# Two dense and two gathered token tiles a stage in plain fp32, with the branch laid beside the up projection

## The chip, the cores and the metric

The kernel runs on the 8 cores of one Trainium2 chip (two dies of four cores). Each core takes 512 of the 4096 tokens, so there is no traffic between cores. The metric is the device time in microseconds of the slowest core.

## The reference

The input is 8 sequences of 512 tokens with 512 features. Three sublayers follow each other, each with a layer norm ahead of it and a residual around it: a product-key feed-forward net, a low-rank branch with a butterfly, and the same feed-forward net again with the same weights.

```python
x = x + 0.5 * ffn(layernorm(x))
x = x + attn(layernorm(x))
x = x + 0.5 * ffn(layernorm(x))

def attn(u):                       # rank 64, butterfly of 6 levels of 2x2 factors
    state = apply_butterfly(u @ W_b_rank @ W_b_state, A_factors)
    return state @ W_c_rank @ W_c_model + D_vec * u

def ffn(x):                        # 4 heads, 128 keys a side, top 8, 4096 experts
    q = (x @ Wq).reshape(b, t, H, 2, DK)
    sim1, sim2 = q1 . keys[:, :, 0], q2 . keys[:, :, 1]
    s1, i1 = top_k(sim1, 8); s2, i2 = top_k(sim2, 8)
    all_scores, all_indices = s1 + s2, i1 * 128 + i2          # 64 of each a head
    final_scores, pk = top_k(all_scores, 8); idx = all_indices[pk]
    hidden = silu(x . e_down[idx]) * relu(final_scores)        # 32 picks a token
    return sum(hidden * e_up[idx])
```

An index past 4095 reads the last expert, so all picks with i1 of 32 or more fall together on expert 4095.

## The kernel before

A core has four tiles of 128 tokens. A **stage** is one feed-forward net; there are two, with the low-rank branch between them. In a stage a tile is worked in one of two ways.

A **dense** tile (three of the four, tiles 1 to 3) is multiplied with all 4096 experts. The down loop goes over 32 blocks of 128 experts: `down(s, i)` makes the hidden values of block i, ScalarE applies silu (`silu`), and they are multiplied with a gate matrix that is zero but for the token's picks. The gates come in batches of 8 token groups from one-hot products on TensorE (`gates`, L1036), for which VectorE makes one-hots (L796 to L807) and ScalarE places values (`place_values`, L543); there are four batches a tile. The up loop then goes over the same 32 blocks (`up(s, u, d)`) and sums into one PSUM bank per tile.

A **gathered** tile (tile 0) fetches only its picks' rows. GpSimd issues an indirect DMA per pick (`gather`, L406; rows past the table are skipped), VectorE forms x . e_down (`project`, L820), ScalarE applies silu and the weight (`pick_hidden`, L550 and L553), and VectorE adds the scaled e_up row (`add`, L836). There are 33 picks a stage, the first of them the last expert for all clamped indices. At first the sum lies in SBUF (`acc`), from pick `DOWN_PICKS` on in PSUM (`acc_p`, a bank of `B`). A ring of `NROW` = 5 row slots lies between gather and add.

Precision: each dense product is made of three fp32r matmuls over a high and a low part of both operands:

```python
for k, (a, b) in enumerate(((H, H), (H, L), (L, H))):
    ins = pe.matmul(out, lhs(a), rhs(b), start=first and k == 0, stop=last and k == 2)
```

Nearly all TensorE work has therefore the line L988. ScalarE casts the high part of every weight block (`weights_high`, L505), GpSimd or VectorE subtracts for the low part (`weights_low`, L385 and L866), and the hidden values are split likewise (`hidden_high` L582, `hidden_low` L392 and L849). `raw` holds two pairs of blocks as they come from HBM, `w` six split blocks. Half of the low parts are stored to HBM in the first stage and read again in the second (`lows`).

Searching a tile means queries (TensorE), scores (TensorE), the best 8 of 128 keys a side on VectorE (`best_values` L697, `best_places` L706, in two halves of two heads each), and `merge`, ten short dependent VectorE steps (L733 to L776) that give the indices and weights.

Each engine's order is written out by hand, with semaphores between. Between the stages the order on TensorE is: the end of up(0), for each tile a transpose, `branch_rank`, `branch_diagonal`, `branch_out`, then a second transpose, the queries of two pairs of tiles, the scores, and only then the down loop of the second stage. On VectorE the searches and merges of the first tiles stand there too.

## Time and profile before

| | |
|---|---|
| median of 3 runs | 446.13 us (445.9 to 453.21) |
| span of the profiled execution, core 2, the slowest of 8 | 447.3 us |
| spans of the 8 cores | 437.5 to 447.3 us |
| TensorE matmul, busy | 389.0 us (87%) |
| VectorE, busy | 355.3 us (79%) |
| GpSimd, busy | 245.7 us (55%) |
| ScalarE, busy | 228.4 us (51%) |
| mean granted TensorE clock of core 2 | 0.969 |

The profile is of one execution; its span is 1.2 us above the median. PE is TensorE, PEld its weight loads, DVE VectorE, ACT ScalarE, POOL GpSimd and SP the queue of the plain DMAs. A granted clock of 1.00 is the upper level, 2.4 GHz; half of it is 1.2 GHz.

### The profile page before, as it was taken

Reading aid. Unit: us, or ns where it says so; the run is one execution under the profiler, and the core shown is the slowest. Engines: PE = TensorE matmul, PEld = TensorE weight load, DVE = VectorE, ACT = ScalarE, POOL = GpSimd, SP = SyncE. Lnnn points to the kernel's source line nnn. Section 1 sums busy time; section 2 is a strip of 40 time slices with the busy share of each in tenths; the row PEclk is TensorE's granted clock in tenths of the full one; section 3 lists DMA queues with packets and bytes.
Section 4 is the critical chain, followed back from the end, with each engine's and each line's share of the span. In section 5 each row is a group of like instructions: output and inputs, shape, how many; then the busy total and the mean of one; then the engine's idle time right before and its main releaser. Section 6 shows DMA issues by size and latency. Waiting matters only on the chain.

```text
span 447.3 us, 8563 instructions; the slowest of 8 cores (437.5 to 447.3 us)
## 1 busy us (share of the span) xinstructions
PE 389.0 (87%) x2173; PEld 345.1 (77%) x2173; DVE 355.3 (79%) x840; ACT 228.4 (51%) x573; POOL 245.7 (55%) x244
## 2 busy tenths in 40 slices
PE   5798739879898979899869999799999996989887
PEld 5798639879888857667757889799999994767765
DVE  2699946998476989999874589848756598899995
ACT  2333327557646555656622313567776655565561
POOL 3827996486855679889521100001415155989872
PEclk9899959989998999999989999989999999999999
DMA  7407554576444435455360122715544432434542
GB/s 187 135 1 202 177 151 132 134 221 215 126 155 124 130 117 153 147 166 189 132 228 8 48 96 73 249 58 188 194 153 144 151 114 96 128 123 138 171 148 95
DMA packets 30065, 62.59 MB, mean 140 GB/s; under 512 B 9707, under 2 KB 10347, under 8 KB 30016
## 3 DMA queue, kind: packets, MB, share of 16 engines
q1 hardware_dynamic: 20512, 54.05, 37.8%
q0 software_dynamic: 9504, 7.98, 6.7%
q8 instruction: 19, 0.31, 0.3%
q14 instruction: 30, 0.25, 0.2%
HBM read 79.21 MB, written 9.44 MB: 198 GB/s over the span
## 4 chain that ended last, share of the span: by engine, by line
PE 39%; DVE 17%; issue 15%; DMA 12%; ACT 8%; POOL 7%; DVEq 0%; ACTq 0%; SPq 0%; POOLq 0%
PE B L988 22%; PE O L1036 8%; DMA rows<-experts,idx 6%; PE O L988 5%; DMA raw<-weights 4%; DVE w L866 4%; DVE rows L820 3%; DVE B L836 3%; ACT w L505 3%; POOL hs L392 3%; ACT hot L543 3%; DMA hid<-query_weights 2%; POOL w L385 2%; DVE gated L802 1%; PE O L1100 1%
## 5 line engine op out<-in xcount | busy, mean ns | idle before, releaser
L988 PE MATMUL O<-w,hs 128*128 128x512 f32 x576 | 138.8, 395 | 16.7 <-POOL hs L392 9.3
L988 PEld LDWEIGHTS O<-w,hs 128*128 128x128 f32 x576 | 105.6, 188 | 48.6 <-issue 27.4
L988 PE MATMUL B<-xT,w 128*128 128x384 f32 x768 | 141.2, 340 | 0.0
L988 PEld LDWEIGHTS B<-xT,w 128*128 128x128 f32 x768 | 133.9, 190 | 0.1
L406 POOL DMA_INDIRECT rows<-experts,idx x64 | 79.3, 1239 | 60.2 <-DVE share L766 37.2
L505 ACT CAST w<-raw 128x512 fp32r<-128x512 f32 x128 | 78.3, 616 | 26.2 <-DMA raw<-weights 17.9
L385 POOL TENSOR_TENSOR w<-raw,w 128x512 fp32r<-128x512 f32 x36 | 49.2, 1378 | 49.8 <-ACT w L505 49.4
L1036 PE MATMUL O<-hot 128*128 128x128 f32 x384 | 53.8, 300 | 22.9 <-ACT hot L543 19.1
L1036 PEld LDWEIGHTS O<-hot 128*128 128x128 f32 x384 | 51.0, 212 | 26.8 <-issue 26.8
L392 POOL TENSOR_TENSOR hs<-hid,hs 128x384 fp32r<-128x384 f32 x56 | 59.7, 1069 | 14.2 <-ACT hs L582 13.0
L866 DVE TENSOR_TENSOR w<-raw,w 128x512 fp32r<-128x512 f32 x60 | 60.6, 1011 | 2.5 <-ACT w L505 2.5
L543 ACT COPY hot<-gated 32x256 f32<-32x256 f32 x96 | 38.7, 403 | 17.1 <-DVE gated L802 16.2
L858 DVE TENSOR_TENSOR hid<-hid,O 128x288 f32<-128x288 f32 (+2 forms) x24 | 16.3, 680 | 36.9 <-ACT hid L563 29.1
L550 ACT ACTIVATE hval<-hval 128x1 f32<-128x1 f32 x66 | 13.4, 203 | 57.4 <-DVE rows L820 55.2
L443 POOL TENSOR_TENSOR hid<-hid,tmp 128x128 f32<-128x128 f32 (+1 forms) x28 | 20.6, 757 | 36.9 <-ACT hid L533 33.6
L820 DVE SCALAR_TENSOR_TENSOR rows<-rows,B 128x512 f32<-128x512 f32 x50 | 33.8, 677 | 3.3 <-DMA rows<-experts,idx 3.3
L836 DVE SCALAR_TENSOR_TENSOR B<-rows,hval,B 128x512 f32<-128x512 f32 x48 | 35.7, 743 | 0.0
L582 ACT CAST hs<-hid 128x384 fp32r<-128x384 f32 x64 | 32.0, 503 | 0.2 <-issue 0.2
L807 DVE TENSOR_TENSOR hot<-iota,pick 128x1024 f32<-128x1024 f32 x24 | 31.1, 1295 | 0.0
L836 DVE SCALAR_TENSOR_TENSOR acc<-rows,hval,acc 128x512 f32<-128x512 f32 x14 | 21.2, 1511 | 12.4 <-ACT hval L553 12.4
L988 PE MATMUL B<-xT,wq 128*128 128x256 f32 x192 | 25.5, 293 | 6.2 <-DVE xT L681 6.2
L988 PEld LDWEIGHTS B<-xT,wq 128*128 128x128 f32 x192 | 24.6, 201 | 7.4 <-issue 7.4
(99 smaller groups left out, 407.4 us busy)
## 6 DMA issues: line engine op xcount, KB each, us to landing
raw<-weights SPq DMA_DIRECT2D x64, 512.0 KB
lows<-w SPq DMA_DIRECT2D x16, 512.0 KB, 5.2
w<-lows SPq DMA_DIRECT2D x16, 512.0 KB, 5.3
xres<-x SPq DMA_DIRECT2D x4, 256.0 KB, 5.6
hid<-query_weights SPq DMA_DIRECT2D x2, 512.0 KB, 7.8
rows<-last_expert POOLq DMA_DIRECT2D x2, 512.0 KB
rows<-experts,idx POOLq DMA_INDIRECT x64
y<-xres SPq DMA_DIRECT2D x4, 256.0 KB, 2.1
```

Source lines behind the costliest of these rows:

```text
L385: pool.tensor_tensor(slot[:, L, :], raw[:, n // 2 % NR, n % 2, :], slot[:, H, :].bitcast(F32), ALU.subtract).then_inc(split_pool, 1)
L392: pool.tensor_tensor(slot[:, L, :], hid[:, u, :], slot[:, H, :].bitcast(F32), ALU.subtract).then_inc(hid_low_pool, 1)
L406: pool.indirect_dma_start(slot, None, experts_d, bass.IndirectOffsetOnAxis(ap=idx[:, k - 1:k], axis=0), bounds_check=last_expert, oob_is_e ...
L505: act.copy(w[:, n % NW, H, :], raw[:, p % NR, n % 2, :]).then_inc(w_high, 1)
L543: ins = act.copy(hot1[rows_of, n % 2, q, :, :], gated1[rows_of, n % 2, :, :])
L582: act.copy(hs[:, u % NH, H, :], hid[:, u, :]).then_inc(hid_high, 1)
L807: dve.tensor_tensor(hot2[:, n % 2, :, :], iota2[:].unsqueeze(1).to_broadcast([P, GB, P]), picks[:, 1, :].unsqueeze(2).to_broadcast([P, GB, ...
L820: dve.scalar_tensor_tensor(out=down_row, in0=down_row, scalar=1.0, in1=xs_row, op0=ALU.mult, op1=ALU.mult, accum_out=hval[:, 0, k:k + 1]). ...
L836: dve.scalar_tensor_tensor(out=sum_out, in0=up_row, scalar=hval[:, 2, k:k + 1], in1=sum_in, op0=ALU.mult, op1=ALU.add).then_inc(added, 1)
L866: dve.tensor_tensor(slot[:, L, :], raw[:, n // 2 % NR, n % 2, :], slot[:, H, :].bitcast(F32), ALU.subtract).then_inc(split_dve, 1)
L988: ins = pe.matmul(out, lhs(a), rhs(b), start=first and k == 0, stop=last and k == 2)
L1036: ins = pe.matmul(out[:, g, :], hot2[:, n % 2, g, :], hot1[:, n % 2, :, g, :], start=True, stop=True)
```

## The change

It gives up the split in high and low parts. All matmuls are plain fp32, on the tensors as they come from HBM; `raw`, `hs`, `lows`, the casts and the subtractions are gone, and `w` has 8 slots of a pair of blocks that the DMAs fill directly. Two tiles a stage are dense and two gathered: in the first stage tiles 0 and 1 are gathered and 2 and 3 dense, in the second the other way round. A loop step of the down loop is now a **duo**, two blocks, and there are 16. There are 8 gate batches a stage instead of 12, and 66 picks instead of 33, with a ring of 10 row slots. The products of a pick go to a buffer of their own (`products`), x and the running sum of a gathered tile are both in PSUM banks (`X_BANK`, `SUM_BANK`); a few picks (6 in the first up loop, 4 in the second stage) are scaled by ScalarE and added by GpSimd (`POOL_ADDS`). `GROUPS` says how many picks each duo has beside it: 29 in the first stage, 28 in the second, the rest beside the up loop. The one-hot of the blocks is made once a tile for all 32 groups (`blocks_hot`), and GpSimd makes the gated values (`values`).

Tiles 0 and 1 are finished as soon as their picks are summed. Their branch, second layer norm, queries and scores stand inside the first up loop (`EARLY_AT`, `TAKE_DVE`), and they are the dense tiles of the second stage. Tiles 2 and 3, dense in the first stage, have their branch and search inside the second down loop (`NEXT_AT`, `SEARCH_AT`) and their gathers start at its duo 8 (`FETCH_AT`).

```diff
+TILES = [(0, 1, 2, 3), (2, 3, 0, 1)]
+ND = 2
+DT = ND * P
+SEARCH = [(0, 2, 3, 1), (2, 3, 0, 1)]
...
+DUOS = STEPS // 2
+NWP = 8
+NROW = 10
...
+GATES_AT = [[2, 4, 6, 7, 9, 11, 12, 13], [0, 1, 3, 5, 7, 9, 10, 12]]
...
+GROUPS = [[0, 0, 5, 1, 0, 1, 3, 3, 4, 3, 1, 2, 0, 1, 4, 1], [0, 0, 0, 0, 0, 0, 0, 6, 2, 4, 3, 4, 0, 4, 0, 5]]
+FETCH_AT = [1, 8]
+LAG = 2
+
+POOL_ADDS = [(1, 5), (22, 12)]
...
+EARLY_AT = [(7, 10, 10, 15, 16, 22), (25, 26, 26, 29, 31, 31)]
+
+TAKE_DVE = (35, 38, 48, 51)
...
+        w = sb("w", [P, NWP, 2, D])
+        rows = sb("rows", [P, NROW, 2 * D])
...
-                if STEPS <= p - NR < STEPS + STEPS // 2:
-                    sp.wait_ge(w_high, 2 * (p - NR) + 2)
-                elif p >= NR:
-                    sp.wait_ge(*low_done(2 * (p - NR)))
-                    sp.wait_ge(*low_done(2 * (p - NR) + 1))
-                sp.dma_start(raw[:, p % NR, :, :], weights_d[p % STEPS].rearrange("p (j d) -> p j d", j=2)).then_inc(raw_in[p % NR], 16)
-
...
-            def keep_low(p):
-
-                sp.dma_start(lows_d[p], slots(p)).then_inc(stored[p % (NW // 2)], 16)
-
-            def low_again(p):
-
-                q = p - NW // 2
-                sp.wait_ge(used, 2 * q + 2)
-                sp.wait_ge(*kept(2 * (p - STEPS)))
-                sp.dma_start(slots(p), lows_d[p - STEPS]).then_inc(low_in[p % (NW // 2)], 16)
...
+                if p >= NWP:
+                    sp.wait_ge(used, p - NWP + 1)
+                sp.dma_start(w[:, p % NWP, :, :], weights_d[p % STEPS].rearrange("p (j d) -> p j d", j=2)).then_inc(w_in[p % NWP], 16)
...
-            def weights_low(n):
-
-                pool.wait_ge(w_high, n + 1)
-                if NW <= n < STEPS + NW:
-                    pool.wait_ge(*kept(n - NW))
-                slot = w[:, n % NW, :, :]
-                pool.tensor_tensor(slot[:, L, :], raw[:, n // 2 % NR, n % 2, :], slot[:, H, :].bitcast(F32),
-                                   ALU.subtract).then_inc(split_pool, 1)
-
-            def hidden_low(s, u):
-
-                pool.wait_ge(hid_high, s * STEPS + u + 1)
-                slot = hs[:, u % NH, :, :]
-                pool.tensor_tensor(slot[:, L, :], hid[:, u, :], slot[:, H, :].bitcast(F32), ALU.subtract).then_inc(hid_low_pool, 1)
-
             last_expert = pool.to_reg(E - 1)
 
+            def row_add(s, k):
+
+                if not pool_adds(s, k):
+                    return
+                n = s * ALL_PICKS + k
+                t = TILES[s][k // PICKS]
+                pool.wait_ge(scaled, rows_scaled(n))
+                if rows_scaled(n) > 1:
+                    pool.wait_ge(added_pool, rows_scaled(n) - 1)
+                pool.tensor_tensor(xres[:, t, :], xres[:, t, :], rows[:, n % NROW, D:2 * D], ALU.add).then_inc(added_pool, 1)
+
...
-            def weights_high(n):
-
-                p = n // 2
-                act.wait_ge(raw_in[p % NR], 16 * (p // NR + 1))
-                if n >= NW:
-                    act.wait_ge(used, n - NW + 1)
-                act.copy(w[:, n % NW, H, :], raw[:, p % NR, n % 2, :]).then_inc(w_high, 1)
...
-            def hidden_high(s, u):
-
...
+                if j == 0:
+                    dve.wait_ge(xs_up, 2 * s + g + 1)
+                if n >= 2:
+                    dve.wait_ge(projected, n - 1)
+                dve.scalar_tensor_tensor(out=products[:, n % 2, :], in0=rows[:, n % NROW, 0:D], scalar=1.0, in1=K[:, X_BANK[g], :],
+                                         op0=ALU.mult, op1=ALU.mult, accum_out=hval[:, 0, k:k + 1]).then_inc(projected, 1)
...
-                up_row = rows[:, n % NROW, D:2 * D]
-                if k == 0:
-                    dve.tensor_scalar(acc[:], up_row, hval[:, 2, k:k + 1], None, ALU.mult).then_inc(added, 1)
+                if k == first_of_dve(s, g):
+                    dve.tensor_scalar(total, row, hval[:, 2, k:k + 1], None, ALU.mult).then_inc(added_dve, 1)
                 else:
-                    dve.wait_ge(added, n)
-                    if k == DOWN_PICKS:
-                        dve.wait_ge(silu_done, (s + 1) * STEPS)
-                    sum_in = acc[:] if k <= DOWN_PICKS else acc_p
-                    sum_out = acc[:] if k < DOWN_PICKS else acc_p
-                    dve.scalar_tensor_tensor(out=sum_out, in0=up_row, scalar=hval[:, 2, k:k + 1], in1=sum_in,
-                                             op0=ALU.mult, op1=ALU.add).then_inc(added, 1)
+                    dve.wait_ge(added_dve, row_added(n)[1] - 1)
+                    dve.scalar_tensor_tensor(out=total, in0=row, scalar=hval[:, 2, k:k + 1], in1=total,
+                                             op0=ALU.mult, op1=ALU.add).then_inc(added_dve, 1)
...
-            def weights_low(n):
-
-                dve.wait_ge(w_high, n + 1)
-                if n < STEPS + NW:
-                    dve.wait_ge(*kept(n - NW))
-                slot = w[:, n % NW, :, :]
-                dve.tensor_tensor(slot[:, L, :], raw[:, n // 2 % NR, n % 2, :], slot[:, H, :].bitcast(F32),
-                                  ALU.subtract).then_inc(split_dve, 1)
...
-            def three(out, lhs, rhs, first, last):
-
-                for k, (a, b) in enumerate(((H, H), (H, L), (L, H))):
-                    ins = pe.matmul(out, lhs(a), rhs(b), start=first and k == 0, stop=last and k == 2)
-                return ins
...
-                n = s * ITEMS + i
-                pe.wait_ge(*low_done(n))
-                if s:
-                    pe.wait_ge(w_high, n + 1)
-                if i >= 4:
-                    pe.wait_ge(silu_done, s * STEPS + i - 3)
-                else:
-                    pe.wait_ge(q_low, (s + 1) * QUERIES)
-                for c in range(KC):
-                    ins = three(B[:, i % 4, 0:DT], lambda a: w[:, n % NW, a, c * P:c * P + P],
-                                lambda b: xT[:, b, c, P:], c == 0, c == KC - 1)
+                duo_w = weights_at(s * STEPS + i)
+                if i >= 2:
+                    pe.wait_ge(silu_done, s * DUOS + i - 1)
+                for b in range(2):
+                    for c in range(KC):
+                        ins = pe.matmul(down_out(i)[:, b, :], duo_w[:, b, c * P:c * P + P], xT[:, c, DT:], start=c == 0, stop=c == KC - 1)
                 ins.then_inc(used, 1)
 
             def up(s, u, d):
 
-                n = s * ITEMS + STEPS + u
-                if d == 0:
-                    pe.wait_ge(*low_done(n))
-                    if s:
-                        pe.wait_ge(w_high, n + 1)
-                    pe.wait_ge(*hidden_low_done(s, u))
-                ins = three(O[:, d, :], lambda a: hs[:, u % NH, a, d * P:d * P + P],
-                            lambda b: w[:, n % NW, b, :], u == 0, u == STEPS - 1)
-                if d == ND - 1:
+                duo_w = weights_at(s * STEPS + DUOS + u // 2)
+                if gated_first(s, u // 2):
+                    pe.wait_ge(*gated(s, u // 2))
+                ins = pe.matmul(K[:, OUT_BANK[d], :], hid[:, u, d * P:d * P + P], duo_w[:, u % 2, :], start=u == 0, stop=u == STEPS - 1)
```

TensorE, the place between the stages. `ident` lines are transposes, L1100, L1108 and L1113 the branch, `wq` the queries, `keys` the scores, L1036 the gates. Before, from the end of the first up loop to the first gates of the second stage (the counts are of matmuls):

```order
L988 MATMUL O<-w,hs 128x512 x120
L1091 MATMUL B<-ident,xs 128x128 x4
L988 MATMUL O<-w,hs 128x512 x6
L1100 MATMUL O<-hid 64x128 x4
L1108 MATMUL B<-hid 128x128 x4
L1091 MATMUL B<-ident,hid 128x128 x4
L1113 MATMUL B<-M,hid 128x512
```

and the last of them:

```order
L1007 MATMUL B<-ident,hid 128x128 x4
L988 MATMUL O<-keys,hs 128x256 x12
L988 MATMUL B<-xT,wq 128x256 x24
L988 MATMUL O<-keys,hs 128x256 x12
L988 MATMUL B<-xT,wq 128x256 x24
L988 MATMUL O<-keys,hs 128x256 x24
L988 MATMUL B<-xT,w 128x384 x96
L1036 MATMUL O<-hot 128x128 x8
```

Now, with L1012 the up projection, L1037, L1044, L1050 and L1052 the branch, L963 the queries, L970 the scores, L989 the gates and L1004 the down projection:

```order
L1012 MATMUL K<-w,hid 128x512 x2
L1044 MATMUL K<-uT,wb 64x128 x4
L1050 MATMUL K<-diag,uT 128x128 x4
L1052 MATMUL K<-M,zT 128x512
L1012 MATMUL K<-w,hid 128x512 x6
L945 MATMUL K<-ident,xs 128x128 x4
L1012 MATMUL K<-w,hid 128x512 x2
L963 MATMUL K<-xT,wq 128x128 x16
L970 MATMUL K<-keys,qT 128x256 x4
L1012 MATMUL K<-w,hid 128x512 x4
L989 MATMUL K<-hot 128x128 x8
L1004 MATMUL K<-xT,w 128x256 x8
```

The branch, queries and scores of a tile stood in one block without other matmuls; now up matmuls stand between them, and the last up matmul is followed by gates and down.

VectorE, the up loop of the first stage. Before (L820 project, L836 add, L866 the low part of a weight block, L849 of a hidden one):

```order
L836 SCALAR_TENSOR_TENSOR B<-rows,hval,B 128x512
L820 SCALAR_TENSOR_TENSOR rows,hval<-rows,B 128x512
L866 TENSOR_TENSOR w<-raw,w 128x512
L836 SCALAR_TENSOR_TENSOR B<-rows,hval,B 128x512
L849 TENSOR_TENSOR hs<-hid,hs 128x384
L820 SCALAR_TENSOR_TENSOR rows,hval<-rows,B 128x512
L866 TENSOR_TENSOR w<-raw,w 128x512
```

Now (L775 project, L787 the first add of a tile and L790 the others, L812 the residual, L646 to L650 the statistics and L657 the layer norm):

```order
L775 SCALAR_TENSOR_TENSOR products,hval<-rows,K 128x512
L790 SCALAR_TENSOR_TENSOR K<-rows,hval,K 128x512
L775 SCALAR_TENSOR_TENSOR products,hval<-rows,K 128x512
L787 TENSOR_SCALAR K<-rows,hval 128x512
L812 TENSOR_TENSOR xres<-K,xres 128x512
L646 BN_STATS stat<-xres 128x6
L648 BN_AGGR stat<-stat 128x2
L650 TENSOR_SCALAR stat<-stat 128x1
L775 SCALAR_TENSOR_TENSOR products,hval<-rows,K 128x512
L790 SCALAR_TENSOR_TENSOR K<-rows,hval,K 128x512
L775 SCALAR_TENSOR_TENSOR products,hval<-rows,K 128x512 x2
L790 SCALAR_TENSOR_TENSOR K<-rows,hval,K 128x512
```

The subtractions are gone and picks follow each other directly; what stood behind the last up matmul stands between picks.

## Rows read from the trace of the kernel before

**Rows 1.** The page: span, and busy time of TensorE and VectorE.
```profile
span 447.3 us, 8563 instructions; the slowest of 8 cores (437.5 to 447.3 us)
...
PE 389.0 (87%) x2173; PEld 345.1 (77%) x2173; DVE 355.3 (79%) x840; ACT 228.4 (51%) x573; POOL 245.7 (55%) x244
```

**Rows 2.** Windows, core 2: start, down, up, between, down, up, end.
```profile
core 2: us, PE busy (x) PEld busy (x) DVE busy (x) ACT busy (x) POOL busy (x), PEclk, DMA share, GB/s
0.00:35.90 35.90, 26.49 (x193) 25.96 (x194) 22.62 (x80) 10.69 (x16) 18.50 (x23) 0.95 0.40 102
35.90:149.80 113.90, 95.73 (x578) 93.34 (x577) 89.05 (x207) 61.02 (x149) 81.04 (x86) 0.93 0.54 166
149.80:229.80 80.00, 71.27 (x299) 53.47 (x297) 74.68 (x131) 44.25 (x124) 59.94 (x54) 1.00 0.50 156
229.80:270.40 40.60, 35.43 (x246) 30.32 (x246) 27.40 (x96) 10.59 (x24) 4.42 (x8) 0.96 0.20 67
270.40:366.20 95.80, 91.08 (x578) 89.45 (x577) 68.20 (x207) 60.22 (x147) 22.64 (x25) 0.98 0.47 152
366.20:444.10 77.90, 68.98 (x289) 52.53 (x287) 72.63 (x124) 41.66 (x117) 59.11 (x52) 1.00 0.40 125
444.10:447.30 3.20, 0.02 (x1) 0.00 (x0) 0.69 (x1) 0.00 (x0) 0.00 (x0) 0.97 0.43 164
```

**Rows 3.** Chain that ended last: start us, us, what (count of instructions).
```profile
55.39 4.21 DMA raw<-weights
63.03 3.75 PE O L1036 x16
...
103.48 1.78 PE O L1036 x16
105.26 4.16 PE B L988 x24
...
170.55 4.11 DMA rows<-experts,idx
...
239.93 1.05 PE B L1113 x2
...
431.62 12.52 PE O L988 x54
```

**Rows 4.** Rows of picks: duration ns min/median/max, first and last start us.
```profile
L406 POOL DMA_INDIRECT rows<-experts,idx x64: 993/1278/2009, 87.1 to 430.0; - x64
...
L836 DVE SCALAR_TENSOR_TENSOR B<-rows,hval,B x48: 739/743/751, 167.1 to 438.9; 128x512 f32<-128x512 f32 x48
...
L836 DVE SCALAR_TENSOR_TENSOR acc<-rows,hval,acc x14: 741/1818/2275, 130.1 to 377.1; 128x512 f32<-128x512 f32 x14
```

**Rows 5.** VectorE, timeline of the second up loop: add, project, low part, add.
```profile
406.56 0.74 DVE L836 SCALAR_TENSOR_TENSOR B<-rows,hval,B 128x512 f32<-128x512 f32 x1
407.22 0.68 DVE L820 SCALAR_TENSOR_TENSOR rows<-rows,B 128x512 f32<-128x512 f32 x1
...
407.83 1.31 DVE L866 TENSOR_TENSOR w<-raw,w 128x512 fp32r<-128x512 f32 x1
409.06 0.74 DVE L836 SCALAR_TENSOR_TENSOR B<-rows,hval,B 128x512 f32<-128x512 f32 x1
```

**Rows 6.** VectorE, timeline: the first two halves of a search.
```profile
24.05 0.88 DVE L697 MAX8 v<-O 128x8 f32<-128x128 f32 x4
...
26.34 0.87 DVE L697 MAX8 v<-O 128x8 f32<-128x128 f32 x4
```

**Rows 7.** Groups of merge steps: count, busy us, mean ns, idle before.
```profile
L753 DVE TENSOR_TENSOR s<-s,i 128x256 bf16<-128x256 bf16 x16 | 9.0, 603 | 0.0
...
L737 DVE MAX8 f<-s 128x8 f32<-128x64 f32 x32 | 4.7, 208 | 0.0
```

**Rows 8.** The one-hot over 128 columns on VectorE, durations.
```profile
L807 DVE TENSOR_TENSOR hot<-iota,pick x24: 1177/1216/2472, 51.9 to 351.7; 128x1024 f32<-128x1024 f32 x24
```

**Rows 9.** End of the program, timeline: output DMAs.
```profile
440.48 4.85 SPq L361 DMA_DIRECT2D y<-xres  x4
```

1216 lines of the change are left out of this document (613 added, 603 removed).

## The prediction

> **What bounds the kernel now.** I read the page first: TensorE is busy for 389.0 of 447.3 us, VectorE for 355.3 [rows 1]. Neither is a bound of the whole, so the next view is the windows by stretch [rows 2]; the reader is to see there which engine is full in which stretch. In the start (35.9 us) nothing is. In the first down loop (113.9 us) TensorE has 95.7 us, part of them at the lower clock: the chain of waits shows its matmuls behind the DMA of a block of weights (4.21 us) and then a first batch of gates of 3.75 us, where a later one takes 1.78 [rows 3]. With two raw slots and a cast and a subtraction behind each, the weights come late there. In the up loops (80.0 and 77.9 us) TensorE has 71.3 and 69.0, VectorE 74.7 and 72.6: both are nearly full. Between the stages lie 40.6 us in which no work on experts is done. The second down loop (95.8 us) has TensorE at 91.1: it is the bound.
>
> **TensorE's new work.** The trace has plain fp32 in the gates: 8 matmuls of 128 columns in 1.78 us, 0.2225 us each [rows 3]. I take this as the price per 128 columns. The bound above is the branch's 512-column product, 1.05 us or 0.2625 per 128 columns, with a handoff in it [rows 3]. The bound below: the fp32r matmuls take 12.52/54 = 0.232 us for 512 columns, 0.058 per 128 [rows 3], so that plain fp32 costs 3.8 times as much; if a fixed part of some 0.01 us a matmul is in it, wide ones come to 0.21 per 128 columns (3.6 us less a loop). I take the row nearest in kind, back-to-back fp32, unchanged. A down loop has 32 blocks of 4 matmuls of 256 columns, 256 units: 57.0 us. An up loop has 64 matmuls of 512 columns, 256 units: 57.0 us. Before, a down loop cost 32 x 2.08 = 66.6 us (24 matmuls in 4.16) and an up loop 288 x 0.232 = 66.8 [rows 3]. Gates: 8 x 1.78 = 14.2 us a stage instead of 21.4. A tile's branch and search: two sets of transposes 0.6 each, rank and diagonal 1.0 each, the last product 1.05 [rows 3], 16 query matmuls 3.56, scores 8 units 1.78: 9.6 us (the transposes, the rank and the diagonal are my estimates, 4 matmuls of 128 columns each at 0.15 to 0.25).
>
> **VectorE's new work.** In the second up loop an add starts 0.66 us before the projection, and the projection 0.61 us before the next instruction [rows 5]: a pick costs 1.27 us. There are 132 picks instead of 66: 168 us. The sum stays in PSUM throughout, where an add takes 0.743 us in 48 of 48 cases; the adds to `acc` in SBUF, median 1.818 [rows 4], are gone. Gone as well are 60 subtractions of about 1.2 us [rows 5] and the other splits. A search is two halves of 2.3 and 2.1 us [rows 6], 4.4 us; a merge is about 5.5 us: six groups of rows between 9.0 and 4.7 us for 8 merges, 37.3 in all, make 4.7, and small steps and their waits the rest [rows 7]. A one-hot is 1.14 us from start to start, 1.216 in duration [rows 8].
>
> At one place a rule speaks against the change. The rows: adds with two SBUF operands vary from 0.74 to 2.3 us, those into PSUM by 0.012 us [rows 4], and the one-hot, with both inputs in SBUF, reaches 2.472 instead of 1.2 [rows 8]. The Trainium skill, SBUF — State Buffer, "Who interferes with whom", says that such a VectorE instruction and a GpSimd instruction that reads SBUF lock each other out for a whole instruction. GpSimd now also makes the gated values, gates of 512 columns and 10 row adds, and by that rule one-hots and gates on VectorE wait for it. The trace agrees in kind. The price, from the rows alone, is up to 1.3 us for each VectorE instruction with two SBUF operands that meets one of GpSimd's; the picks, whose sums are in PSUM, lose nothing.
>
> **The sum, stretch by stretch.** I followed the written order of the engines with these prices.
>
> Start to first down: the queries of tile 0 need the query weights, whose DMAs stand second and third, as before; its queries, scores, the queries of tiles 2 and 3 (7.1 us) and their scores end at about 29.3 us (before 35.9).
>
> First down loop: TensorE has 57.0 + 14.2 + 6.0 (tile 1's transposes, queries, scores) = 77.2 us. VectorE has one-hots 9, gate products 4.6 (estimated by their columns), two searches and merges 19.8, 29 picks 36.8: 70 us. Each is waited for by the other. The first gates wait for search and merge of tiles 0 and 2 on VectorE, which end at about 40 us, when TensorE has done two duos and stood 4 us; that batch costs 1.8 more at the lower clock, as in [rows 3]. Later TensorE stands about 5 us: for tile 3's merge, for the last gates (VectorE has picks and a search ahead of the gate products), and for the state matrix. 77.2 + 4 + 1.8 + 5 = 88.0 (before 113.9). Gone is the wait for split weights: 8 slots of a pair take 7.1 us a pair of duos, the DMA of a pair 4.2 [rows 3].
>
> First up loop: 57.0 + 2 x 9.6 = 76.2, and 1.3 us of waits: 77.5 (before 80.0). VectorE has 37 picks, 6 of whose adds GpSimd makes (43 us), and 5 us of tile 0's residual and norms: it has tile 1 ready about 51 us into the loop, where TensorE comes to it at 54. The cover is thin: each 3 us that VectorE is later here come on the path. Behind that the last 12.4 us of up matmuls cover tile 1's chain, and VectorE's search and merge of tile 0 end with TensorE.
>
> Between the stages: the two dense tiles' residual adds, 1.3 us (before 40.6).
>
> Second down loop: 57.0 + 14.2 + 19.2 = 90.4 of TensorE, plus 5.6 us of waits (the first gate product waits for the first silu, the branches of tiles 2 and 3 for VectorE): 96.0 (before 95.8). The smaller experts' work is paid back by two tiles' branch and search.
>
> Second up loop: TensorE 57.0, but VectorE enters about 11 us late, with 38 picks left: 48.3 us, less two adds by GpSimd, plus what is queued: 59.7 (before 77.9). GpSimd needs 1.28 us and a gap of 0.16 per gather [rows 4], about the pace of VectorE; ten slots against a landing of 4.11 us [rows 3] hide it.
>
> End: three residual adds and the output DMAs, whose last takes 2 to 3 us [rows 2, 9]: 5.5.
>
> 29.3 + 88.0 + 77.5 + 1.3 + 96.0 + 59.7 + 5.5 = 357.3 us. I add 9 us for what such a walk leaves out: 16 rounds of gates with about 0.3 us of handoffs each (5), and two more falls of the clock at 1.8 (4). That is 366 on the slowest core's span of 447.3; the median stands 1.2 lower: **365 us**, 18% less than 446.13. Two per cent, 9 us, is about what a measurement tells from no change.
>
> **Rivals.**
> Lock: if VectorE's one-hots and gates lose 1.3 us at most of their 15 places a stage, 20 us in all land where VectorE leads: 385. For it the 2.472 [rows 8], against it that GpSimd has no more subtractions and that the median one-hot is 1.216. Chance 0.12. The Trainium skill's section on who interferes with whom (SBUF — State Buffer) would have it so.
>
> Turns: in the down loops the two engines wait for each other at each duo, since ScalarE takes silu, gate copies and picks in one order and there are two banks for down results instead of four. If VectorE's 70 and 84 us stretch TensorE's loops by another fifth of their shorter side, 25 us come on: 390. For it: before, TensorE stood 18 us in the first down loop [rows 2]. Chance 0.12.
>
> Wide fp32 at the upper bound: 0.2625 per 128 columns adds 0.04 x 1024 = 41 us, less some that VectorE hides: 400. Chance 0.06.
>
> Picks stay at the pace of before: an add follows the next at 2.50 us [rows 5]. If this is the gather's pace and not that of the subtraction between, 75 picks beside the up loops cost 1.23 more each, less 22 of slack: 366 + 70 = 436, within two per cent of now or a little faster. Against: [rows 5] show the subtraction filling the gap. Chance 0.03.
>
> Slower: the picks' instructions are held by GpSimd as the SBUF adds are, since GpSimd now issues twice the gathers. At 1.818 instead of 0.743 us [rows 4] 132 picks cost 142 us more, 499 with the slack taken off. It decides from 0.7 us a pick on (366 + 92 = 458). Against: 48 PSUM adds beside gathers, none over 0.751. Chance 0.03.
>
> That the matmuls don't get cheaper at all would need 0.26 us per 128 columns in both loops (66.7/256), which is the upper bound.
>
> **How the numbers follow.** The walk 0.62 (350 to 378), lock 0.12, turns 0.12, wide fp32 0.06, pace 0.03, slower 0.03, and 0.02 below 350. From 348 to 398 lie the walk, lock, turns and a part of the fourth, above 0.8. Faster by over 2%: all but slower and half of the pace's case and a rest, 0.95; within 2%: 0.02; slower: 0.03.
>
> **What would show it.** Down matmuls at 0.445 us and up at 0.89 us in rows of 8 and 64; duos without a wait for weights; the start of down at about 29, of up at 117, of the second stage's gates at 196, of the last up loop at 292 us; a pick at 1.27 us in the last loop; TensorE about 330 us busy. It would be wrong if up matmuls cost 1.0 us, if GpSimd's gathers stand before picks ("waits for rows"), or if gates wait for gate products at most duos.

## The result, and the profile after

The changed kernel takes **414.54 us** (median of 5 runs, 411.37 to 435.17) against 446.13 us for the kernel before: 0.927 of it, 95% interval 0.922 to 0.932. The forecast was 365 us with a range of 348 to 398. The direction is right, the time is 50 us off and outside the range. Medians here are over all executions of a kernel, while ratios and their intervals leave out those in which a die shows a lower clock and a longer time, so a ratio can differ a little from the quotient of two medians.

The page of the changed kernel (core 3, to be held against [rows 1]) already shows two of three differences from the forecast: TensorE is busy for 363 us where 330 were forecast, and the granted clock (PEclk, tenths, 40 slices) stands at 8 for long stretches. The profiled execution is one of the longer ones (435.17 us), because of its cores 0 to 3; where a core is not named below I read core 6, whose die took 400.4 to 402.6 us.

```profile
span 433.6 us, 6466 instructions; the slowest of 8 cores (400.4 to 433.6 us)
...
PE 363.3 (84%) x1457; PEld 259.5 (60%) x1457; DVE 307.0 (71%) x869; ACT 141.1 (33%) x436; POOL 211.8 (49%) x240
...
PEclk9988688688878788888899999998569999999955
```

The windows of core 6, in the stretches of [rows 2] (start, down, up, between, down, up, end):

```profile
0.00:31.50 31.50, 21.92 (x120) 19.58 (x121) 19.39 (x70) 6.35 (x12) 16.49 (x33) 1.00 0.73 218
31.50:133.00 101.50, 93.12 (x434) 80.61 (x432) 83.29 (x247) 41.85 (x126) 63.51 (x72) 0.82 0.50 132
133.00:223.50 90.50, 89.34 (x260) 46.64 (x260) 67.24 (x177) 27.33 (x93) 40.99 (x42) 0.82 0.52 141
223.50:224.70 1.20, 0.03 (x1) 0.00 (x0) 0.98 (x4) 0.00 (x0) 0.60 (x2) 1.00 0.09 34
224.70:329.20 104.50, 95.18 (x516) 83.51 (x516) 75.63 (x238) 42.75 (x115) 52.75 (x56) 0.92 0.36 106
329.20:396.70 67.50, 67.45 (x128) 28.38 (x128) 57.32 (x135) 23.34 (x90) 38.36 (x38) 0.81 0.45 125
396.70:400.80 4.10, 0.03 (x1) 0.00 (x0) 1.38 (x2) 0.00 (x0) 0.00 (x0) 0.67 0.42 158
```

The column behind the busy times is the granted clock: 0.82, 0.82, 0.92, 0.81. In [rows 2] it lay between 0.93 and 1.00. At 0.81 the last loop's 128 up matmul instructions (64 matmuls) fill its stretch: 67.45 of 67.50 us.

The price of the matmuls, from the chain that ended last (start us, us, what; each fp32 matmul is two instructions, so x16 is a block pair of 8). First core 6 at 0.81 and, ahead of it, the first gates at half clock as in [rows 3]:

```profile
45.78 3.75 PE K L989 x16
49.53 7.93 PE K L1004 x32
...
77.00 4.20 PE K L1004 x16
...
329.25 67.49 PE K L1012 x128
```

and the same chain of a run at full clock (experiment 1 below, core 6):

```profile
85.12 3.46 PE K L1004 x16
88.58 1.78 PE K L989 x16
```

3.46/8 is 0.433 us a down matmul at full clock (forecast 0.445) and 4.20/8 = 0.525 at 0.81; an up matmul takes 67.49/64 = 1.055 at 0.81, and 55.2/64 = 0.862 in windows at full clock (forecast 0.89). The prices of plain fp32 were right for the clock that they assumed.

A pick costs VectorE what was forecast, 1.27 us from start to start, but GpSimd needs 1.30 us for each gather. VectorE and GpSimd in the last loop of core 6 (start us, us):

```profile
340.61 0.68 DVE L775 SCALAR_TENSOR_TENSOR products<-rows,K 128x512 f32<-128x512 f32 x1
...
341.88 0.68 DVE L775 SCALAR_TENSOR_TENSOR products<-rows,K 128x512 f32<-128x512 f32 x1
```
```profile
340.41 1.00 POOL L380 DMA_INDIRECT rows<-experts,idx  x1 [0.30 <-issue]
341.72 1.00 POOL L380 DMA_INDIRECT rows<-experts,idx  x1 [0.30 <-issue]
```

The third difference is on one die only. On core 3 TensorE makes matmuls of one tile's queries one at a time, with idle time that has no releaser ("issue"), and ScalarE and VectorE stand likewise:

```profile
295.76 1.39 PE L963 MATMUL K<-xT,wq 128*128 128x128 f32 x11
298.29 0.27 PE L963 MATMUL K<-xT,wq 128*128 128x128 f32 x1 [1.13 <-issue]
301.45 0.37 PE L963 MATMUL K<-xT,wq 128*128 128x128 f32 x1 [2.90 <-issue]
```
```profile
ACT hid L511 <- remote: 18.2, 2, 12.1
ACT hval L529 <- issue: 17.5, 15, 3.7
PE K L963 <- issue: 15.6, 10, 2.9
DVE K L790 <- issue: 8.1, 5, 2.5
```

The same 32 matmul instructions take 3.74 us in one go on core 6. Summed over the rows of that view with the releaser "issue" or "remote", cores 0 to 3 stand 38 to 56 us on ScalarE, 11 to 23 on VectorE and 5 to 18 on TensorE; cores 4 to 7 under 1 us on each. In the kernel before every core has under 3. I call this **the standing**, and the die without it the quiet die.

### The profile page after: what moved, and what is told of

Read it like the earlier page. It is cut to its first block, busy times and chain, and to the rows that moved or that the text cites. A ratio compares the mean times of both kernels' runs of the same rounds, so it can differ in the third digit from the quotient of the medians.

```text
span 433.6 us, 6466 instructions; the slowest of 8 cores (400.4 to 433.6 us)
## 1 busy us (share of the span) xinstructions
PE 363.3 (84%) x1457; PEld 259.5 (60%) x1457; DVE 307.0 (71%) x869; ACT 141.1 (33%) x436; POOL 211.8 (49%) x240
## 4 chain that ended last, share of the span: by engine, by line
PE 54%; DVE 18%; issue 15%; ACT 5%; another core or an unknown queue 4%; DVEq 3%; POOL 1%; DMA 1%; ACTq 0%; POOLq 0%
PE K L1004 17%; PE K L1012 15%; PE K L963 6%; DVE K L790 6%; PE K L989 6%; DVE products L775 3%; PE K L970 2%; PE K L952 2%; DVE i L671 2%; ACT hot L521 1%; DVE v L666 1%; PE K L1052 1%; PE K L1056 1%; PE K L1050 1%
## 5 line engine op out<-in xcount | busy, mean ns | idle before, releaser
L380 POOL DMA_INDIRECT rows<-experts,idx x128 | 130.7, 1021 | 73.4 <-DVE K L790 34.3
L1004 PE MATMUL K<-xT,w 128*128 128x256 f32 x512 | 131.3, 419 | 0.0
L1012 PE MATMUL K<-w,hid 128*128 128x512 f32 x256 | 123.6, 643 | 2.2 <-issue 2.2
L1004 PEld LDWEIGHTS K<-xT,w 128*128 128x128 f32 x512 | 107.5, 213 | 18.2 <-issue 1.1
L790 DVE SCALAR_TENSOR_TENSOR K<-rows,hval,K 128x512 f32<-128x512 f32 x118 | 88.7, 752 | 25.3 <-ACT hval L533 13.0
L775 DVE SCALAR_TENSOR_TENSOR products<-rows,K 128x512 f32<-128x512 f32 x132 | 86.5, 680 | 12.6 <-issue 5.9
L1012 PEld LDWEIGHTS K<-w,hid 128*128 128x128 f32 x256 | 51.7, 205 | 68.3 <-issue 68.2
L529 ACT ACTIVATE hval<-hval 128x1 f32<-128x1 f32 x132 | 26.2, 199 | 104.7 <-DVE products L775 80.4
L989 PE MATMUL K<-hot 128*128 128x128 f32 x256 | 38.2, 313 | 13.3 <-ACT hot L521 10.3
L989 PEld LDWEIGHTS K<-hot 128*128 128x128 f32 x256 | 36.9, 225 | 16.9 <-issue 16.3
L533 ACT ACTIVATE hval<-hval,share 128x1 f32<-128x1 f32 x132 | 38.9, 294 | 12.8 <-issue 0.5
L963 PE MATMUL K<-xT,wq 128*128 128x128 f32 x192 | 26.9, 293 | 16.6 <-issue 15.6
L963 PEld LDWEIGHTS K<-xT,wq 128*128 128x128 f32 x192 | 25.1, 206 | 20.0 <-issue 19.9
L970 PE MATMUL K<-keys,qT 128*128 128x256 f32 x64 | 17.1, 419 | 3.3 <-ACT qT L502 2.5
```

Source lines behind the costliest of these rows:

```text
L380: pool.indirect_dma_start(slot, None, experts_d, bass.IndirectOffsetOnAxis(ap=idx[:, g, j - 1:j], axis=0), bounds_check=last_expert, oob_i ...
L529: act.activation(hval[:, 1, k:k + 1], hval[:, 0, k:k + 1], ACT.Silu).then_inc(pick_silu, 1)
L533: act.activation(hval[:, 2, k:k + 1], hval[:, 1, k:k + 1], ACT.Copy, scale=share[:, g, j:j + 1]).then_inc(weighted, 1)
L775: dve.scalar_tensor_tensor(out=products[:, n % 2, :], in0=rows[:, n % NROW, 0:D], scalar=1.0, in1=K[:, X_BANK[g], :], op0=ALU.mult, op1=AL ...
L790: dve.scalar_tensor_tensor(out=total, in0=row, scalar=hval[:, 2, k:k + 1], in1=total, op0=ALU.mult, op1=ALU.add).then_inc(added_dve, 1)
L963: ins = pe.matmul(K[:, at, h * P:h * P + P], wq[:, h // 2, c, h % 2 * P:h % 2 * P + P], xT[:, c, cols], start=c == 0, stop=c == KC - 1)
```

## The experiments

Times are medians of the slowest core. Times of single cores or of the quiet die are those of the profiled execution, unless another is named. The experiments were made in five groups, each on one chip and beside the kernel before, which took 445.8 us (experiments 1 to 4), 446.7 (5, 6, 10, 11), 446.4 (7, 9, 12), 447.5 (8's first two, 13, 14) and 446.9 (8's last two).

### Is it the clock?

**1. Zero weights.** `"weights": np.zeros_like(np.concatenate([down, up]))`

> Edit: the array of dense weights that all DMAs of blocks read holds zeros; the rows gathered for picks keep their values, and every instruction, wait and DMA stays. It leaves out the values of the dense part. Clock theory (the 49 us between forecast and result are mostly TensorE's work at a granted clock of 0.81, which comes only when the multiplied numbers are not zero): no stretch at 0.81 on any core; a down batch of 8 takes 3.46 us everywhere instead of 4.21, the last up loop's matmuls 0.86 instead of 1.065; the undisturbed die's cores, now 400 us, come to 360-372, and the slowest core to 362-385. Rival (structure: handoffs, first waits, VectorE's pace are what the forecast missed, and the clock falls with load whatever the numbers): 0.81 stays, die 1 stays at 395-402, the slowest at 408-415. A second rival (the clock is real but VectorE is the bound behind it): no 0.81, but die 1 at 385-395.

Measured 404.4 us; cores 4 to 7 took 395.7, 388.5, 392.5, 390.5, cores 0 to 3 395.9 to 401.8. Six cores show no 0.81, and their work on TensorE is as forecast (330 us busy on core 6), yet they end at 390 to 402. So the clock explains 8 to 10 us of the quiet die, not 49; my theory falls, and the second rival (something else behind the clock) holds. The first down loop is as long without any 0.81 (101.4 us on core 6, mean clock 0.93 with its falls to half clock) as at 0.82 (101.5). Two cores of the quiet die, 4 and 5, had 0.81 for 152 and 156 us in spite of the zeros.

**2. Two cores of each die with real weights.** `for c in (0, 1, 4, 5): inputs[c]["weights"] = zeros`

> Edit: cores 0, 1, 4 and 5 (two of each die) get zeros as dense weights, the other four the real ones; instructions and DMAs are the same on all. It leaves out the values of the dense part on four cores. If the lower grant is given to a die by what its cores draw together (and two are too few), no core shows 0.81 and cores 2, 3, 6 and 7 with real numbers run at 360-385 us. If each core earns its own grant, cores 2, 3, 6 and 7 stay at 0.81 for about 250 us of their span and at about 400-413 us, while 0, 1, 4, 5 are 360-375. If numbers have no part in it, all stay as they are (399-413).

406.5 us. Real weights on cores 2 and 3: no 0.81. On 6 and 7: 237 and 236 us of it. Zeros on 0 and 1: none; on 4 and 5: 156 us. In this execution the grant went by pairs of cores, neither by die alone nor by numbers alone. In another of the four executions all of cores 4 to 7, two of them with zeros, had a mean clock of 0.82 and took 408 to 410 us, so a whole die can have it as well. What decides it stays open.

Its price is seen in the control of experiment 8: in one execution cores 2 and 3 had a mean clock of 0.861 and took 400.4 and 399.9 us, in another 0.896 and 0.893 and took 391.0 and 391.9. It is **9 us**. The traces show where it falls. The second stage starts at 224.7 us on core 6 of the changed kernel, where 0.81 covers the whole first up loop (55 to 218 us), but at 220.2 on core 0 of the control, where it ends earlier (16 to 176 us), just as on core 6 of experiment 1 without any (220.1). From there to the end core 6, with 0.81 again from 305 us on, takes 176.1 us and core 0 171.0.

The Trainium skill, TensorE: Matmul & The Clock Gate, the note on the peak-current limiter in Part 1, has a clock of 13/16 that takes a whole die once three of its cores run dense matmuls, and that all-zero operands do not bring. The level agrees with our 0.81, and so does its absence on six cores with zero weights in experiment 1. That two cores of a die have it and two have not does not agree, nor that cores 4 and 5 have it with zero weights, and in the zero-weight run of experiment 8 six cores of eight, for 141 to 156 us each (their tokens and gates are not zero); here the measurement decides.

**3. No cold gaps.** Ahead of the first gates 30 matmuls of the identity, ahead of the last gates of stage two 26:

```
+ pe.wait_ge(silu_done, silus)
+ for _ in range(count):
+     pe.matmul(K[:, bank, 0:P], ident[:], ident[:], start=True, stop=True)
```

> Edit: 30 matmuls of the identity (128 columns) on TensorE before the first gates of the first stage and 26 before the last gates of the second, where it waited 7.2 and 6.7 us for VectorE. Theory A (the step from half clock to full clock in the middle of dense work is what brings 0.81): without the falls 0.81 stays away in one or both places; die 1 comes from 400 to 375-390. Theory B (0.81 comes from the dense plain fp32 work itself): 0.81 is as long as before or begins some us earlier; gained are only the batches at half clock, 1.8 to 2 us in each place: die 1 at 394-400, median 406-415. Rival: the fillers come after the wait has ended and cost their own time, 3 to 6 us more, 403-408 on die 1.

413.1 us. On six cores 0.81 stayed away altogether, cores 4 and 5 took 391.7 and 388.4 us; on cores 6 and 7 it came at 17 us, before the fillers. Against the 400.8 us of core 6 the two cores of the quiet die without any 0.81 gain 9 to 12 us. Whether the slowest core, which has the standing, gains is not shown: the four executions took 406.0 to 419.3 us, those of the changed kernel, on another occasion, 411.4 to 435.2. With the fillers the first gates take 2.02 us instead of 3.75, and the first down loop of core 5 97.2 us.

**4. Plain fp32 in the kernel before.** In `three`: `return pe.matmul(out, lhs(H).bitcast(F32), rhs(H).bitcast(F32), start=first, stop=last)`

> Edit in the kernel before: each group of three fp32r matmuls (high-high, high-low, low-high) becomes one plain fp32 matmul of the high parts; splits, stores, waits and DMAs stay. It leaves out the low parts of the products. Per block a down step then costs 4 x 3 x 0.2165 = 2.6 us instead of 2.08 at full clock, an up step 3 x 0.866 = 2.6 instead of 2.09; four loops of 32 are 66 us more, some of which lies in VectorE's time. Clock theory (plain fp32 with real numbers brings 0.81 in any structure): records at 0.81 appear in the dense loops, which never did in the kernel before, and the time is 545-590 us. Rival (0.81 comes from the new schedule, not from the kind of matmul): no 0.81, 490-515 us.

477.2 us (expected without 0.81: 490 to 515), 1.071 of the kernel before (1.067 to 1.074), TensorE 450.8 us busy instead of 389.0, no 0.81 on any core. Plain fp32 with rounded numbers does not bring the grant in that structure (whether the rounding or the structure keeps it away was not tried). It also shows that the type of the matmuls alone costs 31 us with three dense tiles and the splits still made. The gain of the change has to come from its other parts: two dense tiles instead of three, no splits, the branch's place. Of these only the last was measured by itself (experiment 10).

### Which engine?

**5. Half of TensorE's dense work.** `for c in range(2)` in `down`; `K[:, OUT_BANK[d], 0:PAIR]` and 256 weight columns in `up`.

> Edit: a down block sums two of its four chunks, an up matmul makes 256 of its 512 columns; the weights are still loaded whole, the picks are whole. It leaves out half of the dense products. TensorE's dense work falls from 4 x 55.5 to 4 x 27.8 us at full clock, 111 less; VectorE's work is the same (305 us busy, of which 19 in the first 31.5 us). If TensorE sets the pace where the forecast had it (first up, second down, second up loop) nearly all of it goes: 285-315 us. If VectorE and the handoffs do, what stays is 31.5 + 286 of VectorE's work + 25 to 45 of its waits: 342-365. Granted clock: no 0.81, since TensorE is half idle.

398.2 us, quiet die 382.7 to 384.7. There was no 0.81, but many falls to half clock (mean 0.83). 111 us less at full clock bring 16. In the first down loop of core 6 TensorE is busy for 61.8 of 98.0 us and VectorE for 83.7. The theory that TensorE sets the pace is far off, and my estimate for VectorE was 20 to 40 short too.

**6. Short adds.** VectorE's adds take `[:, 0:64]`.

> Edit: VectorE's adds of picks (all but the first two of a tile) take 64 of 512 columns; projections, gathers and TensorE's work are whole. It leaves out most of the gathered sum. An add falls from 0.75 to an estimated 0.2 us, 110 of them, 55-60 us less of VectorE's 305. If VectorE sets the pace behind the clock: die 1 from 400 to 380-390 with the grant of 0.81 where TensorE then leads, the end after TensorE's last matmul 4-6 us on all cores; slowest core 385-398. If TensorE at 0.81 were the bound of die 1: 396-401 there, the slowest 400-410. GpSimd's gather every 1.30 us is the next bound: 38 of them in the last loop are 49 us.

404.9 us, quiet die 397.2 to 398.6. VectorE is 14.7 us lighter in the first up loop, which lasts 90.5 us as before at a clock of 0.83. The first theory (380 to 390) falls; TensorE, busy for 89.4 of these 90.5 us, covers the gain while it has 0.81.

**7. Both.**

> Edit: the half dense products and the short adds together (the two runs before had one of them each). It leaves out half of the dense products and most of the gathered sum. Alone, the lighter TensorE gave 16 us on the undisturbed die (400 to 384) and the lighter VectorE 2 (to 398). If each of the two engines covers the other's gain, both together give far more than 18: 335-352 us on die 1 (VectorE's 384 less its 57). If a third thing (ScalarE's copies, GpSimd's gather every 1.30 us, handoffs) holds both, 370-382.

385.0 us, quiet die 370.8 to 374.7: a third thing holds both. The largest wait of VectorE on core 6 (total, times, longest) names one:

```profile
DVE products L775 <- DMA rows<-experts,idx: 44.2, 46, 3.6
```

The picks wait for rows, and GpSimd issues the gathers. It is not the only one: TensorE waits 25.8 us for ScalarE's copies of gated values, and its clock was lower still (mean 0.77 to 0.80, 0.81 for 121 to 187 us on every core), which was not part of the edit and whose share was not separated. GpSimd was already in the chain without any 0.81 (experiment 1, first up loop, core 6), where its row adds for VectorE stand between its gathers, and tile 1's last rows end the chain:

```profile
167.74 1.00 POOL rows L380
169.04 1.00 POOL rows L380
170.35 1.00 POOL rows L380
171.38 1.29 POOL xres L366
...
181.75 5.72 DMA rows<-experts,idx
```

**8. No adds on GpSimd.** `def pool_adds(s, k): return False`. Run with real and with zero weights, and once more beside the unchanged kernel:

> Edit: GpSimd makes none of its ten row adds (1.28 us each, with a wait for ScalarE's scaling); VectorE adds all picks itself (0.66 us each more). Nothing is left out. If GpSimd's chain of gathers and adds sets the up loops where TensorE does not: cores at full clock in a loop gain 3-6 us there in the first and 1-2 in the second; at 0.81 TensorE is full there (89.3 of 90.5 us) and nothing comes: die 1 398-401, slowest 409-413. If VectorE's pace sets them: 3-6 us worse, slowest 416-420.

> Edit: the same, with zeros as dense weights (leaves out the values of the dense part), so that most cores run at full clock; to be compared with the run with zero weights, where die 1 took 388-396, slowest 404. GpSimd theory: first up loop 86 to 80-82 us, die 1 384-390, slowest 396-401. VectorE theory: die 1 395-400, slowest 406-410.

> Edit: none, the changed kernel again, as the control on one chip for the next run. If the standing is of the kernel and not of one chip, four cores show again 35-60 us of ScalarE without a cause and 405-420 us, the other four none and 399-403; ratio to the kernel before 0.92-0.94.

> Edit: as in the run without GpSimd's adds. On the undisturbed die 386-392, against 399-403 of the control. On the slowest core two theories: the gain of 3-6 us in the loops where GpSimd leads comes there too, and it is 0.98-0.99 of the control; or the tighter gathers bring more standing, and it is 1.00-1.02 of it.

The first two took 423.6 and 425.5 us, on a chip whose cores 4 to 7 have the standing; its quiet die took 387.4 to 388.8 and 389.4 to 390.0. That looks like 12 us off the 400 above, but the control's quiet die took 391 too, so most of it is that 0.81 lasted less long. On the common chip: control 410.2 us (0.918 of before, 0.913 to 0.923), without GpSimd's adds 423.4 (0.936, 0.930 to 0.942). The cores of both, control first:

```profile
core 0: 391.2 us, clock 0.895
...
core 4: 397.0 us, clock 0.895
core 5: 408.4 us, clock 0.879
```
```profile
core 0: 388.8 us, clock 0.894
...
core 4: 407.2 us, clock 0.886
core 5: 418.8 us, clock 0.874
```

On quiet core 0 the run without GpSimd's adds is 2.4 us shorter here, but that is within the scatter: over all executions cores 0 and 1 average 390.0 us with them (387.9 to 392.1) and 389.3 without (386.9 to 393.0). So the adds on GpSimd cost little there, about 1 us, and the gain of 3 to 6 us that I had expected did not come; a likely reason, not tested further, is that VectorE at 1.27 us a pick takes over the lead from GpSimd's 1.30. On the other die their removal costs about 10 us on core 5, whose first up loop grows from 84.6 to 91.6 us.

**9. More adds on GpSimd, picks moved.** First, five picks in VectorE's first wait; then also `POOL_ADDS = [(1, 5), (22, 4)]` and four picks later in the second down loop.

> Edit: the first five gathers are issued before the gated values of the first batch, and their five picks move from the third duo of the first stage to the second, into the 8.0 us in which VectorE stands for the third silu. Nothing is left out. If VectorE's queue is what each later step in the first down loop waits for, 4-6 us come off every core: die 1 394-397, slowest 406-410. If TensorE (at 0.81) covers it, 0-2 us: 398-401 and 410-414.

> Edit: as in the run before, and in the second stage eight adds on GpSimd instead of four, and four picks later in the down loop, so that the last gates come before them. Nothing is left out. VectorE theory: 2-4 us more on the cores whose last loop ends with VectorE (die 0, 15-28 us after TensorE), and TensorE's wait of 6.7 us before the last gates halves on the others: die 1 389-395, slowest 400-407. Rival: GpSimd's adds of 1.28 us delay its gathers, and VectorE waits for rows instead: no better than the run before, or 1-3 us worse.

417.5 and 426.8 us. The first theory is not borne out: with the picks moved the first down loop of core 6 still lasts 101.5 us; its die is at 393 to 396, with 0.81 only from 299 us on. The second is 14 to 21 us worse than that on the quiet die: from the first up loop's end to the second's start core 6 takes 114.3 us instead of 105.7, and VectorE ends 13.5 us behind TensorE. Which of its two edits costs this was not separated.

**10. The branch behind the up loop.** `EARLY_AT` all 31; `TAKE_DVE = (35, 38, 66, 67)`, `TAKE_ACT` all 65, `TAKE_POOL = (42, 65)`.

> Edit: TensorE makes the branches, queries and scores of the two first tiles not within the first up loop but behind all but its last four matmuls, and the other engines' parts stand behind their picks. Nothing is left out. It undoes the overlap with the up projection. Theory: TensorE's 2 x 9.6 us come behind the loop, and with them the chains of VectorE, GpSimd and ScalarE for two tiles, about 2 x 10 us of them (residual, norms, copies, search, merge): first up loop and what follows 25-40 us longer, 437-455 us in all. Rival (VectorE is the bound of the up loop, so that its order changes nothing): under 10 us more, 414-424.

430.1 us (0.963 of before, 0.958 to 0.968); quiet die 416 to 418, 16 us more than in the changed kernel, nearly all in the first up loop (107.2 instead of 90.5 us on core 6). So the overlap brings 16 us, neither 25 to 40 nor under 10. That is close to TensorE's own share of 19 us; little of the other engines' chains comes on top.

### What is the standing?

**11. Plain rows.** `pool.dma_start(slot, last_d)` in place of the gather by index.

> Edit: every gather by index becomes a plain transfer of the same 128 rows of 4 KB from the table of the last expert, issued by GpSimd in the same places. It leaves out the values of the picks. In the kernel after, cores 0 to 3 show 40-56 us of ScalarE, 11-23 of VectorE and 5-18 of TensorE standing with no cause that the trace has; cores 4 to 7 none. Theory: the 128 gathers by index bring it: these stalls go to under 3 us an engine, the cores of die 0 come within 3 us of die 1 and the slowest core, 411-414, to 395-403. Rival: the stalls stay, slowest core 405-414. Besides, GpSimd's 1.03 + 0.30 us a gather becomes about 0.66 + 0.3, and VectorE's 9 us of waits for rows go, some 5 of them on the path.

The standing is gone (at most 1 us an engine on every core), and the dies are alike at 426 to 440. The time rose to 441.6 us, which I had not expected: the gathers skip rows whose index lies beyond the table, plain transfers do not, and the queue moved 69 MB instead of 15 to 20. VectorE waits for rows (core 3):

```profile
DVE products L774 <- DMA rows<-last_expert: 47.4, 46, 2.8
```

**12. All rows real.** `"experts": np.tile(experts, (4, 1))`, bound `4 * E - 1`.

> Edit: the table of experts is laid down four times in a row and the bound of the index raised to its end, so that the indices above 4095, whose rows were skipped before, fetch a row too (with weight zero); the same gathers by index, 3 to 4 times the bytes. Nothing is left out. It asks which part of a gather brings the unexplained standing of ScalarE (40-56 us), VectorE and TensorE on cores 0 to 3. If the skipped rows do, these go as with plain transfers (under 3 us an engine). If the gather by index itself does, they stay (30-60 us of ScalarE) on cores 0 to 3, and 0 on 4 to 7. In either case the queue is as full as with plain transfers, so 425-450 us.

449.6 us. ScalarE stands 27 to 42 us on cores 0 to 3, 0 on the others. So the gather by index brings it, not the skipped rows and not a full queue, which experiment 11 had too (both moved 69 MB).

**13. Paused gathers.** A `pool.memset` of a scratch tile ahead of each, seven weight slots.

> Edit: ahead of each gather GpSimd clears a scratch tile (about 0.95 us), so that gathers leave every 2.3 us or so instead of 1.30, as in the kernel before; the weights have seven slots instead of eight to make room. Nothing is left out. Pace theory for the unexplained standing on cores 0 to 3: ScalarE's falls from 40-56 us to under 10. Presence theory: 128 gathers bring about as much at any pace, 25-50 us. The time itself rises in both, by up to 132 x 1.0 us less what the down loops hide: 450-500.

475.8 us. On cores 4 to 7 ScalarE's standing falls to 4, 18, 11 and 11 us, VectorE's to at most 4, TensorE's to 1 (that die's other kernels on this chip: 41 to 71, 8 to 23, 4 to 20). The largest row left, on core 5:

```profile
ACT hval L536 <- issue: 13.7, 6, 2.7
```

Pace decides most of it, as far as this run separates it: it also has one weight slot less and lasts longer. It fits that the kernel before, whose picks came every 2.50 us [rows 5] and which has half the gathers, had none, and that experiment 8, with nothing between the gathers, has more than its control (ScalarE 40 to 60 us against 33 to 42 on cores 4 to 7).

**14. A version from these findings**: fillers before the first gates, early picks, no adds on GpSimd.

> Edit: the fillers before the first gates only (they kept six of eight cores at 1.0), the five early gathers with their picks in VectorE's first wait, and no adds on GpSimd. Nothing is left out. Theory from the parts: first stage at full clock on most cores (-5 to -8 us), GpSimd's adds gone (-3 to -5), early picks (0 to -3): die 1 384-392, slowest 398-406, 0.89-0.91 of the kernel before. Rival: the fillers start late because of the picks' silus ahead of them, and a pair of cores keeps 0.81 anyway: slowest 408-414.

422.3 us (0.942 of before, 0.935 to 0.948). The fillers did not keep the clock (0.81 began at 16 to 17 us on every core), the quiet die is at 391 to 400, the other at 408 to 421. No version that computes the whole result was shown to beat the changed kernel; the fillers alone (experiment 3, 413.1 us) come near it but were not run beside it.

## Why the prediction was wrong

Stretches in us; core 0 of the control is quiet and has 0.81 in the first stage only (16 to 176 us), core 6 above has it in both, core 5 of the control has the standing:

| | start | down | up | between | down | up | end | sum |
|---|---|---|---|---|---|---|---|---|
| forecast | 29.3 | 88.0 | 77.5 | 1.3 | 96.0 | 59.7 | 5.5 | 357.3 (+9) |
| control, core 0 | 34.5 | 101.0 | 83.5 | 1.2 | 100.1 | 55.2 | 15.7 | 391.2 |
| after, core 6 | 31.5 | 101.5 | 90.5 | 1.2 | 104.5 | 67.5 | 4.1 | 400.8 |
| control, core 5 | 34.1 | 104.0 | 84.6 | 1.2 | 104.7 | 55.2 | 24.6 | 408.4 |

Windows of the first down and up loop, first of core 0 of the control, then of a core without any 0.81 (core 5 of experiment 3):

```profile
34.50:135.50 101.00, 95.89 (x435) 82.58 (x433) 81.37 (x236) 41.85 (x126) 63.03 (x72) 0.79 0.55 134
135.50:219.00 83.50, 81.91 (x260) 42.91 (x260) 67.47 (x177) 27.46 (x93) 40.91 (x42) 0.91 0.61 154
```
```profile
31.50:128.70 97.20, 86.64 (x494) 76.71 (x492) 83.57 (x246) 42.31 (x126) 63.38 (x72) 0.98 0.53 146
128.70:211.80 83.10, 76.71 (x260) 40.44 (x260) 67.21 (x177) 27.57 (x93) 40.90 (x41) 0.98 0.51 150
```

The windows of core 0 and then of core 5 of the control, second stage:

```profile
220.20:320.30 100.10, 90.89 (x516) 80.50 (x516) 73.11 (x220) 43.21 (x115) 50.37 (x53) 0.97 0.40 110
320.30:375.50 55.20, 55.16 (x128) 24.28 (x128) 50.72 (x130) 19.85 (x76) 37.55 (x37) 1.00 0.57 141
375.50:391.20 15.70, 0.01 (x1) 0.00 (x0) 12.12 (x26) 3.48 (x14) 3.36 (x4) 0.65 0.31 84
```
```profile
328.60:383.80 55.20, 55.17 (x128) 24.21 (x128) 46.49 (x118) 17.96 (x68) 37.03 (x37) 1.00 0.50 141
383.80:408.40 24.60, 0.00 (x0) 0.00 (x0) 18.53 (x39) 5.46 (x22) 5.85 (x6) 0.55 0.25 73
```

**Right:** the prices of plain fp32 at full clock and of a pick; the wait for split weights gone; the stage boundary of 1.2 us instead of 40.6; the falls to half clock behind the long waits; the overlap of the branch with the up loop.

**The step that failed is "The sum, stretch by stretch"**, which took each stretch as TensorE's work plus a few waits, and had VectorE and GpSimd keep up beside it. On quiet core 0 it is short by 25 us (391 against 366), and the 0.81 of its first stage is not the reason, since cores without any take as long (390.5 and 392.5 in experiment 1). The terms:

- *First down loop*, +13: I gave VectorE 70 us beside TensorE's 77. It has 81 to 84, because tile 2's merge, half of its search and the one-hot behind it stand in the loop, and the sum counted only two searches and merges there. I also left out the handoff from that one-hot to the gated values on GpSimd and ScalarE's copies, so that the first gates stand at 45.8 us (core 6) instead of about 40. Behind them TensorE at 0.81 needs 87 us to the loop's end without a gap. Without 0.81 VectorE and the handoffs need the same 87 (experiment 1), or 83 with fillers ahead (experiment 3).
- *First up loop*, +6: on core 0 TensorE fills it (81.9 of 83.5 us), as it has 0.81 for the first 41 us. Without 0.81 TensorE is busy for 76.7 us, as forecast (76.2), and the loop still takes 83.1. There the chain of experiment 1 has GpSimd's gathers and row adds in the lead, which the sum did not count in this loop and put "about the pace of VectorE" in the last. Taking the row adds away shortened the loop by under 1 us on core 0, so what GpSimd costs here is not shown by itself.
- *Last loop and end*, +5.7 together: TensorE is done after 55.2 us and the picks are not; the forecast had both end within 59.7.
- Of the rest, +5 are in the start (3 of them against core 6, which has no 0.81 there) and +4 in the second down loop; the 9 us that were added as an allowance come off.

Three of the prediction's own signs of being wrong or off showed. On core 0 of the control VectorE's picks wait for rows 14 times, 11.3 us in all; an up matmul costs over 1.0 us wherever 0.81 is granted; and the starts it named (29, 117, 196, 292 us) stand at 34.5, 135.5, 220.2 and 320.3. The rival "turns" came nearest to this mechanism and named 390 us, with a chance of 0.12; GpSimd was missing in it. The 390 is the time of a quiet core, so it is no hit of the median of 414.5 either.

**Not in the prediction at all:** the grant of 0.81 (9 us where it lasts through the first up loop and comes again in the second stage), and the standing, 17 us between cores 5 and 0 of the control. The slowest core sets the time, so the standing comes on in full: 391 + 17 = 408 on the control. In the profiled execution of the changed kernel cores 4 to 7 took 400.4 to 402.6 us and cores 0 to 3 400.9, 412.8, 416.2 and 433.6.

**Rivals.** Lock: a one-hot takes 1.241 us in the mean of the first down loop (median before 1.216, [rows 8]), and the longest of the eight takes 1.34, so the lock in the Trainium skill (SBUF — State Buffer, "Who interferes with whom") costs next to nothing there. One of six steps of merges takes 1.48 us instead of 0.42, 1.5 us more for the six in all, so what the lock can have cost is far under the 20 us of this rival. Wide fp32 at the upper bound: the figure of 0.2625 us per 128 columns came true at 0.81 (4.20/16), for another reason; without 0.81 it is 0.216. Pace: refuted, a pick takes 1.27. Slower: refuted, adds in PSUM take 0.75; its sum is also off in itself, as 366 + 142 less the 22 us of slack used for the pace gives 486, not 499.

What stays open: what in the chip makes engines stand when gathers by index leave every 1.30 us, on one die only (whether they lack instructions to run, for one, was not tested); and what gives or withholds 0.81, by pairs or by die.

## What to carry to other kernels

When TensorE, VectorE and GpSimd are each busy for more than half of a loop and hand each other work, walk their queues together, instruction by instruction, instead of taking the longest sum; in experiment 7, 105 us less of TensorE's busy time and 48 less of VectorE's (367.1 to 261.5 and 305.2 to 256.9 on core 6) brought 30. Count what the helper engine does per item, too: 1.30 us of GpSimd a gather is a bound for an item that costs VectorE 1.27. Read every core before explaining the slowest one, and run the unchanged kernel beside a candidate on the same chip.
